# Decoder block on one core: loop over batches unrolled, work between the two attentions reordered, one more gather in flight

**Profile.** How to read it: one execution, slowest core, us unless ns; L and a number is a source line. 1 busy time by engine, 2 the same in 40 slices (tenths; PEclk the granted TensorE clock), 3 DMA queues, 4 the chain that set the end, 5 groups by cost and what they waited for, 6 DMA issues and landing times.

```text
span 1922.4 us, 31643 instructions
## 1 busy us (share of the span) xinstructions
PE 1650.6 (86%) x10280; PEld 821.1 (43%) x10280; DVE 1202.1 (63%) x2124; ACT 888.1 (46%) x1582; POOL 428.8 (22%) x543
## 2 busy tenths in 40 slices
PE   7499989797999797979997979899985879898974
PEld 3023325444333254443332554433333547777763
DVE  5577736756777567567775675677767534653433
ACT  2077783341777633427776334277752431111112
POOL 4300004302000043020000530200003202555553
PEclk9599999897999998979998989799997997999987
DMA  5700002723000027230000272200003014454484
GB/s 178 175 5 1 2 19 73 189 48 95 1 2 2 28 74 180 53 89 1 2 1 28 83 180 53 81 2 2 2 1 99 20 45 117 98 103 106 97 221 120
DMA packets 108290, 128.61 MB, mean 67 GB/s; under 512 B 17245, under 2 KB 81757, under 8 KB 108125
## 3 DMA queue, kind: packets, MB, share of 16 engines
q1 hardware_dynamic: 95836, 109.71, 20.9%
q0 software_dynamic: 12288, 16.79, 5.2%
HBM read 84.49 MB, written 40.79 MB: 65 GB/s over the span
## 4 chain that ended last, share of the span: by engine, by line
PE 58%; issue 13%; DVE 10%; DMA 5%; ACT 4%; POOL 4%; SPq 2%; DVEq 0%; ACTq 0%; POOLq 0%
PE banks L1640 12%; PE banks L1606 11%; PE banks L1550 10%; PE banks L1878 3%; PE banks L1891 3%; DMA kst<-x_rows,tok_g 2%; PE banks L1517 2%; PE banks L1541 2%; POOL acc_rows L805 2%; PE banks L1730 2%; PE banks L1590 2%; ACT nmT L948 1%; PE banks L1544 1%; PE banks L1788 1%; PE banks L1610 1%
## 5 line engine op out<-in xcount | busy, mean ns | idle before, releaser
L940 ACT ACTIVATE pT<-banks 128x512 f32<-128x512 f32 x1184 | 645.2, 595 | 275.4 <-PE banks L1606 168.9
L1102 DVE TENSOR_REDUCE nmf<-banks 128x1 f32<-128x1024 f32 x512 | 606.5, 1221 | 183.4 <-PE banks L1550 181.6
L1606 PE MATMUL banks<-qst,kst 99*128 99x512 bf16 x1024 | 351.9, 391 | 17.4 <-DMA qst<-nmT 7.0
L1550 PE MATMUL banks<-kst,qst 96*128 96x512 bf16 x1024 | 327.6, 404 | 34.5 <-DMA kst<-k_parts 23.0
L1640 PE MATMUL banks<-pT,V 128*32 128x512 f32 x2048 | 276.4, 611 | 17.3 <-ACT oT L928 12.3
L1606 PEld LDWEIGHTS banks<-qst,kst 99*128 99x128 bf16 x1024 | 96.2, 98 | 314.2 <-ACT pT L940 188.5
L766 POOL CAST nmp<-nmf 128x16 bf16<-128x16 f32 x64 | 12.7, 199 | 843.7 <-DVE nmf L1102 528.4
L1550 PEld LDWEIGHTS banks<-kst,qst 96*128 96x128 bf16 x1024 | 98.8, 101 | 148.8 <-issue 38.1
L1009 ACT ACTIVATE kst<-banks 128x512 f32<-128x512 f32 x64 | 38.1, 598 | 242.5 <-PE banks L1878 242.5
L1097 DVE TENSOR_REDUCE nmf<-banks 128x4 f32<-128x616 f32 x128 | 99.8, 798 | 74.8 <-PE banks L1544 68.0
L948 ACT ACTIVATE nmT<-banks 6x1024 bf16<-6x1024 bf16 x64 | 64.8, 1013 | 141.7 <-PE banks L1590 139.7
(11 more groups left out here) (193 smaller groups left out, 2262.6 us busy)
## 6 DMA issues: line engine op xcount, KB each, us to landing
qst<-q_parts SPq DMA_DIRECT2D x48, 256.0 KB, 6.1
kst<-k_parts SPq DMA_DIRECT2D x48, 256.0 KB, 4.4
qst<-in_w SPq DMA_DIRECT2D x16, 512.0 KB, 6.5
qxs<-in_w SPq DMA_DIRECT2D x16, 512.0 KB, 4.9
q_parts<-kst SPq DMA_DIRECT2D x48, 128.0 KB, 2.4
qxs<-qx_parts SPq DMA_DIRECT2D x24, 256.0 KB, 5.0
qst<-qx_parts SPq DMA_DIRECT2D x24, 256.0 KB, 5.6
kst<-in_xT SPq DMA_DIRECT2D x4, 1024.0 KB, 5.1
```

The source lines that it names most:

```text
L940: act.activation(pT[:, n % RING_P, :], PS[:, banks[what, n], :], ACT.Exp, scale=scale).then_inc(s_ex, 1)
L1102: dve.tensor_reduce(nmf[:, m % 2, j, t:t + 1], scores.rearrange("p a n -> p (a n)"), AX.X, ALU.max, negate=True).then_inc(s_smu, 1)
L1550: ins = pe.matmul(pair[:, half, :], qst[0:KQ, h, t * P:(t + 1) * P], kst[0:KQ, h, half * N:(half + 1) * N], start=True, stop=True)
L1606: ins = pe.matmul(ps, kst[0:KM, head, kc * P:(kc + 1) * P], qst[0:KM, head, cols], start=True, stop=True)
```

**Starting point.**

- median of 3 runs: 1919.73 us (1914.57 to 1921.86)
- the profiled execution's own time: 1924.2 us
- its span in the profile: 1922.4 us
- granted TensorE clock, mean: 0.926 of full speed
- PE busy: 1650.6 us (86%)
- DVE busy: 1202.1 us (63%)
- ACT busy: 888.1 us (46%)
- POOL busy: 428.8 us (22%)
- chain that ended last: PE 58%, issue 13%, DVE 10%, DMA 5%, ACT 4%, POOL 4%

**Reference program.**

```python
ct_q = x @ Wd_q_w + Wd_q_b
query = heads(ct_q @ Wu_q_w + Wu_q_b) + heads(_rope(ct_q @ Wq_r_w + Wq_r_b, cos, sin))
ct_kv = x @ Wd_kv_w + Wd_kv_b
key = heads(ct_kv @ Wu_k_w + Wu_k_b) + heads(_rope(x @ Wk_r_w + Wk_r_b, cos, sin))
value = heads(ct_kv @ Wu_v_w + Wu_v_b)
attn = softmax(query @ key^T / scale)
x = _layernorm(x + (attn @ value) @ Wo_w + Wo_b)
# cross-attention: the same with q of x, k and v of the context and a mask, by W0..W3, b0..b3
x = _layernorm(x + cross_attention(x, ctx, mask))
probs = softmax(x @ choice_w^T)
G, I = top_k(swapaxes(probs), 256)             # each expert takes 256 tokens of a batch
h = silu(x[I] @ w1);  x_mlp = h @ w2
out = zeros.at[b_idx, I].add(G * x_mlp)
x = _layernorm(x + out)
```

**Patch.** The loop over batches is written out as Python code, so that all waits are on constants. The order of the items between the attentions changes: the first half of the next batch's query is made on TensorE ahead of the turning of the normalised rows, two of the four pieces of the cross-attention's query come after both halves of the keys, and the pieces are counted, split and stored in the new order. The values go from PSUM to SBUF on ScalarE as a copy; GpSimd adds their bias later in one operation (`bias_values`), for which TensorE's first product with the values waits. GpSimd's addition for the second residual (`after_layernorm`) goes from in front of the splits to behind the second group of the cross-attention's maxima; the mask and the next residual go behind the first and second group of the self-attention. The gather of the experts' rows is issued one unit earlier.

```diff
-FRONT = LATENTS + OPERANDS + CONTEXT
+HALF_Q = [("q", "D")] * 4
+KEYS = [("k", "D")] * 8
+VALUES = [("v", "A")] * 4
+FRONT = LATENTS + HALF_Q * 2 + KEYS + VALUES + CONTEXT
...
-EACH = Plan(OUT_SELF + LATENTS + INTO_CROSS + OPERANDS, OUT_CROSS + CONTEXT + ROUTING)
+EACH = Plan(OUT_SELF + LATENTS + HALF_Q + TURNED + HALF_X + HALF_Q + KEYS + HALF_X + VALUES,
+            OUT_CROSS + CONTEXT + ROUTING)
...
+def pieces_between(b):
+    if b < 0:
+        return [(0, i) for i in range(9)]
+    if b == B - 1:
+        return [(b, i) for i in range(9, 13)]
+    return ([(b + 1, 0), (b + 1, 1), (b, 9), (b, 10)] + [(b + 1, i) for i in range(2, 8)]
+            + [(b, 11), (b, 12), (b + 1, 8)])
...
 # SyncE, between the attentions
+                for piece in pieces_between(b):
+                    if piece[1] == 8:
+                        continue
+                    store_piece(piece)
+                    if piece == (b, 10):
+                        stored(piece)
+                        load_stack(qxs[:, :, :], qx_parts, 0, 0, s_qx[0])
+                    elif piece == (b + 1, 5):
+                        stored((b + 1, 3))
+                        load_stack(heads_of(qst, 0), q_parts, 0, 0, s_ql[0])
+                    elif piece == (b, 12):
+                        stored(piece)
+                        load_stack(heads_of(qst, 1), qx_parts, 1, 0, s_qx[1])
                 load_minus_max(b, NG, cross_rows(0))
...
-            with sp.Fori(0, B - 1) as b:
+            for b in range(B - 1):
                 rest_of_batch(b, True)
...
 # GpSimd
-                pool.wait_ge(s_ln, b * 2 * T + T)
-                pool.tensor_tensor(xb[:, :, :], z[:, :, :], brow[:, 3:4, :].to_broadcast([P, T, D]),
-                                   ALU.add).then_inc(s_xb, 1)
-                split(b, 9, 13)
-                if more:
-                    split(b + 1, 0, 8)
-                split_max(b, SM_SELF, NG, SM_CROSS // NG, range(1 if not more else NG))
+                split([piece for piece in pieces_between(b) if piece[1] != 8])
+                cross, own = SM_CROSS // NG, SM_SELF // NG
+                split_max(b, SM_SELF, NG, cross, range(1))
...
+                split_max(b, SM_SELF, NG, cross, range(1, 2))
+                after_layernorm(b)
+                split_max(b, SM_SELF, NG, cross, range(2, 4))
                 if more:
-                    split_max(b + 1, 0, 0, SM_SELF // NG, range(1))
+                    bias_values(b + 1)
+                split_max(b, SM_SELF, NG, cross, range(4, NG))
...
+            gather_next(SLOTS)
             for n in range(UNITS):
                 e, b = unit(n)
-                if n + SLOTS < UNITS:
-                    if n + SLOTS == EARLY * E:
-                        pool.wait_ge(s_x2, B * 32 + START)
-                    wait_apart(pool, s_tk, (n + SLOTS) // SLOTS * 2 + 1, s_gt, n + 1 + START)
-                    gather(n + SLOTS)
+                if n + SLOTS + 1 < UNITS:
+                    gather_next(n + SLOTS + 1)
...
 # ScalarE
+            def values(at):
+                for k in range(4):
+                    idx = at.nth("v", k)
+                    taken_before(at, idx)
+                    act.activation(V[:, 2 * k:2 * k + 2, :, 0:HD],
+                                   PS[:, at.bank(idx), :].rearrange("p (t h d) -> p t h d", t=2, d=HD),
+                                   ACT.Copy).then_inc(s_eva, 1)
...
 # VectorE
-            def values(at):
-                for k in range(4):
-                    idx = at.nth("v", k)
-                    ready(at, idx)
-                    for t in range(2):
-                        ins = dve.tensor_tensor(
-                            V[:, 2 * k + t, :, 0:HD],
-                            PS[:, at.bank(idx), t * D:(t + 1) * D].rearrange("p (h d) -> p h d", d=HD),
-                            brow[:, 0, :].rearrange("p (h d) -> p h d", d=HD), ALU.add)
-                    ins.then_inc(s_evd, 1)
...
 # TensorE
                     latents(at, b + 1)
+                    operands(at, "q", 0)
                 turn_normalised(at, b, "x1T", 0)
                 for i in range(4):
                     if i < 2:
-                        taken_upto(at, at.nth("x1T", 2 * i + 1) + 1)
+                        wait_taken(at, "A", at.nth("x1T", 2 * i + 1) + 1)
+                    elif i == 2 and more:
+                        operands(at, "q", 1)
+                        operands(at, "k", 0)
+                        operands(at, "k", 1)
                     project(at, at.nth("qx", i), w0, xT, i % 2, i // 2)
...
                 if more:
-                    for name in "qk":
-                        for half in range(HALVES):
-                            operands(at, name, half)
                     values(at)
```

More of the change, by code:

```diff
@@ L118, in piece, with stored_upto @@
         return self.nth(name, n)
-PIECES = 13
 RING = 6
[L125 to L131, removed]
+LENT = 2
+def pieces_between(b):
[5 more added lines that the diff above has]
+            + [(b, 11), (b, 12), (b + 1, 8)])
+PIECES = [piece for b in range(-1, B) for piece in pieces_between(b)]
+NUMBER = {piece: n for n, piece in enumerate(PIECES)}
+STORED = [piece for piece in PIECES if piece[1] != 8]
+SLOT = {piece: n % RING for n, piece in enumerate(STORED)}
+def stored_upto(slot, number):
+    return len([piece for piece in PIECES[:number] if SLOT.get(piece) == slot])
 SM_SELF, SM_CROSS = H * T, H * 2
@@ L353, in decoder_block @@
         lent = pT[:, 0:3, :].rearrange("p r n -> p (r n)").bitcast(BF16).rearrange("p (r k n) -> p r k n", r=2, k=3)
-        parts_at = [part[:, i, :, :] for i in range(RING - 2)] + [lent[:, i, :, :] for i in range(2)]
+        parts_at = ([part[:, i, :, :] for i in range(LENT)] + [lent[:, i, :, :] for i in range(2)]
+                    + [part[:, i, :, :] for i in range(LENT, RING - 2)])
         q_room = qst[:, :, :].rearrange("p h n -> p (h n)").bitcast(F32)
@@ L485, in wait_apart, with parts_of @@
                 eng.wait_ge(semaphore, value)
-        def parts_of(i):
-            return [part_x[:, k, :] if i == 8 else parts_at[slot(i)][:, k, :] for k in range(3)]
+        def parts_of(piece):
+            return [part_x[:, k, :] if piece[1] == 8 else parts_at[SLOT[piece]][:, k, :] for k in range(3)]
         from_one = [s_xb, s_item, s_mask, s_p2, s_evd, s_eva, s_x2, s_nt, s_ne, s_gt, s_y, s_si, s_te, s_ye,
@@ L530, in _, with store_piece @@
             load_residual(0)
-            def store_piece(b, i, dst, cols):
-                sp.wait_ge(s_p4, b * PIECES + i + 1)
+            def store_piece(piece):
+                b, i = piece
+                sp.wait_ge(s_p4, NUMBER[piece] + 1)
+                if i < 8:
+                    dst = rows_of(q_parts if i < 4 else k_parts, i % 2, i % 4 // 2)
+                else:
+                    mc, half = (i - 9) // 2, (i - 9) % 2
+                    dst = [qx_parts[k, mc * P:(mc + 1) * P, half * N:(half + 1) * N] for k in range(3)]
                 for k in range(3):
-                    sp.dma_start(dst[k], parts_at[slot(i)][:, k, 0:cols]).then_inc(s_pw[slot(i)], 16)
+                    sp.dma_start(dst[k], parts_at[SLOT[piece]][:, k, :]).then_inc(s_pw[SLOT[piece]], 16)
             def store_context(b):
-                wait_apart(sp, s_p4, b * PIECES + 9)
+                wait_apart(sp, s_p4, NUMBER[b, 8] + 1)
                 for k in range(3):
@@ L544, in store_context, with stored @@
                 wait_apart(sp, s_pwx, b * 48 + 48 + START)
-            def stored(b, i):
-                wait_apart(sp, *[w for r in range(RING) for w in (
-                    s_pw[r], 48 * (b * stored_upto(r, PIECES) + stored_upto(r, i + 1)) + START)])
+            def stored(piece):
+                wait_apart(sp, *[w for slot in range(RING) for w in (
+                    s_pw[slot], 48 * stored_upto(slot, NUMBER[piece] + 1) + START)])
             def rows_of(parts, c, half):
@@ L569, in heads_of @@
                 return stack[:, mc * 8:(mc + 1) * 8, :]
-            def store_front(b, pieces):
-                for i in pieces:
-                    store_piece(b, i, rows_of(q_parts if i < 4 else k_parts, i % 2, i % 4 // 2), N)
             def load_keys(b, thirds):
                 if 0 in thirds:
-                    stored(b, 7)
+                    stored((b, 7))
                 for i in thirds:
@@ L612, in rest_of_batch @@
                 wait_apart(sp, s_qx[0], b * 96, s_qx[1], b * 96, s_ql[1], b * 96 + 96)
[L613 to L618, removed]
-                if more:
[L621 to L625, removed]
-                if more:
-                    stored(b + 1, 3)
-                    load_stack(heads_of(qst, 0), q_parts, 0, 0, s_ql[0])
-                    store_front(b + 1, range(4, 8))
+                if more:
+                    wait_apart(sp, s_ql[0], b * 96 + 96, s_kl[0], b * 96 + 96, s_kl[1], b * 96 + 96)
+                for piece in pieces_between(b):
[11 more added lines that the diff above has]
```

(88 more changed lines are left out.)

59 lines of the change are left out of this document (33 added, 26 removed).

**Estimate beforehand.** TensorE was taken to wait for gathered rows in the expert units and for a late VectorE, splits and SyncE's stores in the middle. Gains 24 + 24 + 2 - 5 = 45 us gave 1875 us, range 1848 to 1903.

**After the run.** The edit saved 1.5% of the run time.

The changed kernel took 1888.41 us (median of 4 runs, 1886.0 to 1892.87), the kernel before beside it 1918.83 us. The ratio is 0.9846, with a 95% interval of 0.9819 to 0.9872: 30 us faster, where 45 were forecast. The profiled execution, the slowest of the four, took 1892.87 us, with a span of 1890.6 us at a mean granted clock of 0.925.

A forecast was written before the change was run, and what follows sets the result against it.

The forecast's parts named there:

- the middle: Between self- and cross-attention: earlier VectorE start, values moved off it; half of a 16.5 us idle ceiling, 8 us, three times: 24 us.
- the loop: Loop over batches: constants instead of loop registers in the waits, forecast to save 2 us.
- GpSimd's additions: Cross-attention and self-attention: GpSimd's bias and residual additions meet the maxima, forecast to cost 5 us.
- The experts: Expert units: gathers issued one unit earlier land before TensorE asks; 24 of 30.5 us waiting saved.
- opposing case: Cross-attention products start 8 us later in three batches, written-out code causes instruction waits: 1935 us; slower by over 0.5%: 0.04.

**Why the prediction was right in sign, with a gain half too large.**

**The outcome.** The kernel took 1888.41 us against 1918.83, inside the forecast range of 1848 to 1903 us; 1875 had been given as the likeliest. The main cause of the gain is the gather of the expert rows issued one unit earlier: added to the kernel with its loop written out, it alone took 1907.96 us down to 1881.56, and TensorE's waits for gathered rows fell from 30.5 us in the kernel before to 2.9 in the changed one. The forecast gain was 45 us and the measured one 30. That this lies inside the range is in part luck: the middle missed by 31 us, and the gathers, the loop and GpSimd's additions, each better than forecast, made up for half of it. With the middle's miss alone the time would have been about 1905 us (an estimate from these differences), outside the range.

**The experts, forecast 24 us, measured 26.4.** Right in mechanism and size. The gather of unit n + 3 stood behind the scatter of unit n - 1, which waits for that unit's output. Issued one unit earlier it no longer does, and only two waits remain, 0.85 and 2.04 us, near the end of the units. In the kernel before, a gather took 2.7 to 3.1 us from its second issue to TensorE's turning in most units, and one more unit of lead hides nearly all of it. By "DMA: Bandwidth & Descriptors" of the Trainium skill (section "Anatomy of one DMA — SWDGE (gpsimd) path"), a transfer issued by GpSimd has about 2 us of fixed cost, mostly the wait for its completion. The trace agrees: the 2.7 to 3.1 us here have the move of the rows in them too.

**The loop, forecast 2 us, measured 10.8.** The profile before had it: TensorE idle 12.0 us in two waits of 5.9 and 6.1 us in front of the first transposition after each return of the loop, put down to "issue". With the loop alone written out the time fell from 1918.74 to 1907.96 us and these waits were down to 1.0 us each. The prediction counted only the arithmetic of the waits. Its opposing case, that written-out code makes the engines wait for their instructions, did not show: that kernel is the faster one by 11 us.

**The middle, forecast 24 us saved, measured about 7 us lost.** This is the step that failed. The prediction halved TensorE's idle time of 16.5 us a batch because VectorE would start its rotary work 9 us earlier and be rid of the values. It did start 8.6 us earlier and finished 7 us earlier. None of it reached the cross-attention. More than half of those 16.5 us was one wait in front of its first maxima product, and in batch 0 this wait grew from 9.1 to 12.6 us. A kernel with the loop written out, the gathers early and the old middle took 1881.56 us, 7 us less than the changed one. From the end of the self-attention to that of the cross-attention it took 138.5, 140.1 and 140.0 us in batches 0 to 2, the changed kernel 143.7, 143.8 and 144.9: 14 us lost, of which batch 3 (136.9 against 130.4 us) gave 6.5 back. Two chains took VectorE's lead away, and they end so close together that moving one alone gives the other:

- The values went to the end of ScalarE's queue, behind the splits of all twelve pieces. In batch 0 TensorE waited for them until 352.7 us, though VectorE was through at 341.5. This is the wait that holds in the changed kernel. With the values back on VectorE the maxima started 6 to 8 us sooner, and the kernel was 7 us slower, since TensorE then stood 7 to 8 us in front of the fifth group of maxima.
- The last two pieces of the cross query were split and stored last, so their stacked load was issued at 359.05 us instead of 345.67, and the fifth group of maxima, which reads it, cannot start before it has landed: in the changed kernel and three variants with this order it started 10.1 to 10.7 us after the load's issue in batch 0, and 0.1 us after the landing. In the changed kernel that held TensorE up by 1.0 us at most, as the late maxima hid it. With SyncE sending a maxima row ahead of that load the kernel took 1907.02 us: 19 us lost by one order in a queue. With all four query pieces early, the three stretches were 2.4 to 3.6 us shorter, 140.5, 141.4 and 141.3 us; more than half of that was again the start of the maxima, as ScalarE came to the values 3.7 us sooner. So the late query pieces cost by way of both chains.

The prediction said that these two pieces "now close the chain" and still booked a gain, and its opposing case had the cross-attention's first products start 8 us late. Beside the kernel before, the trace shows a start of the maxima 1.8 to 2.7 us later and a way from there to the first score product 1.6 to 2.8 us longer. A ceiling of idle time was halved where each of the queues of VectorE, ScalarE, GpSimd and SyncE should have been followed to its end.

Batch 3 gained by a step that the prediction did not name. There the new order sends the load of the first half of the stacked queries behind two stored query pieces and not behind four, 39.5 us after the end of the self-attention instead of 43.9 in the kernel before, and the first maxima product, which starts 0.2 us after that load's landing, comes 5.0 us sooner. No run changed that order alone, but the 0.2 us hold in all ten kernels.

Not settled: what a middle without both chains would reach. With the queries early and the values on VectorE, the maxima rows waited for SyncE's queue (1888.05 us), and no run here lightened that queue.

**GpSimd's additions, forecast 5 us lost, measured about nothing.** With both moved to behind the seventh and eighth group of maxima the kernel took 1889.68 us against 1888.41. One of them had run beside VectorE's routing in batch 3 before, and a VectorE operation that takes 0.36 us took 4.55 us beside the 4.56 us addition. Moved away it gained nothing there: VectorE then waited 4.4 us for TensorE instead, and the routing ended 45.7 us after the end of the self-attention, against 46.0. "SBUF — State Buffer" of the Trainium skill (section "Who interferes with whom") says that a VectorE instruction with two inputs in SBUF and a GpSimd instruction that reads SBUF need the same port, an exclusive lock, and that the later one is blocked until the other has ended. The trace agrees: both operations are of these kinds, VectorE's started 0.2 us behind the addition and ended 0.2 us behind it.

**What to carry to other kernels.**

Look for waits put down to "issue" in front of the first instruction after a loop's return: here they told of 12 us, and 11 came off when the loop was written out. Where a producer works in a ring of buffers, ask whether the issue for the next unit stands behind work that waits for this unit; one unit earlier was worth 26 us here. An earlier start of one engine is worth nothing until each queue behind it has been followed: when several end within a few microseconds, moving one gives the next, and what is put last in a queue (here the values on ScalarE and two pieces on SyncE) sets the new end. Before a slow operation is blamed for a gain, compare when the work behind it ended: here 4.2 us less in one operation moved that end by 0.3 us.

**What was not expected of the hardware.**

- A return of the hardware loop cost TensorE 5.9 and 6.1 us of standstill in this kernel, against 0.99 us of wait at the same place in straight code. What TensorE waited for in that time is not shown.
- A VectorE operation on 128 x 192 elements took 4.55 us beside a GpSimd addition of 128 x 2048, and 0.36 us without it.
- Six DMA issues in a row by SyncE took 3.8 us; the load so issued let TensorE go on 10.1 to 10.7 us after its first issue, with the 16 DMA engines busy 92% of the time (355 to 372 us of the changed kernel).
